# Batch 0 takes its gating logits in column groups with one softmax for four tiles, and ctx's maxima are spread one step sooner

## What was changed

Two things move. In TensorE's queue the spread of ctx's maxima goes in front of the low part of V's last chunk instead of behind it. In batch 0 `logit_products` goes away: nothing but the turning of y's tiles 2 and 3 is woven into the V products (three matmuls later in the weave than it was), and all four tiles' logits are made by `logit_groups(0)` during the attention product of batch 1, with one `take_lparts`, one exponential and one softmax. In VectorE's queue `softmax_down(0)` and `softmax_up(0)` now stand behind the first and the second `add_attn` of batch 1, and `weigh` of tiles 0 and 1 behind them.

```diff
@@ -130,7 +130,7 @@
             return (G[0], G[1], F[3], F[2])[t] if b == 0 else F[t]
 
         def logit_bank(b, t):
-            return (G[2] if b == 0 and t < 2 else G[3])[:, t * K:(t + 1) * K]
+            return G[3][:, t * K:(t + 1) * K]
 
         def turned_xq(t):
             return G[3][:, :].bitcast(F16).rearrange("p (a c s) -> p a c s", a=2, c=C)[:, t % 2]
@@ -236,10 +236,6 @@
             return 0 if b == 0 else C * (b + 1) if b == 1 else C * (b + 2)
 
 
-        def softmaxes(b, p=0):
-            return p + 1 if b == 0 else b + 2
-
-
         def xq_turns(b, h):
             return 16 * (b + h)
 
@@ -536,12 +532,12 @@
                                      bias=b1[:, e:e + 1], scale=wdown[:, 0:1]).then_inc(relu_ready, 1)
 
             def take_lparts(b):
-                act.wait_ge(lparts_ready, b)
+                act.wait_ge(lparts_ready, b + 1)
                 nc.scalar.activation(lparts[:, :], G[3][:, :], ACT.Copy).then_inc(lparts_out, 1)
 
-            def exp_low(b, p=0, tiles=slice(0, T)):
-                act.wait_ge(low_ready, softmaxes(b, p))
-                nc.scalar.activation(ex[:, tiles, :], low[:, tiles, :], ACT.Exp).then_inc(ex_ready, 1)
+            def exp_low(b):
+                act.wait_ge(low_ready, b + 1)
+                nc.scalar.activation(ex[:, :, :], low[:, :, :], ACT.Exp).then_inc(ex_ready, 1)
 
             def hi_z(b, t):
                 act.wait_ge(z_ready, T * b + t + 1)
@@ -616,10 +612,10 @@
             scaled_of(1, 1, 1)
             for e in range(C):
                 relu_half(0, 1, e)
-            exp_low(0, 0, slice(0, 2))
+            take_lparts(0)
+            exp_low(0)
             hi_z(0, 0)
             hi_z(0, 1)
-            exp_low(0, 1, slice(2, 4))
             scale_half(2, 0, 0)
             hi_z(0, 2)
             hi_z(0, 3)
@@ -819,26 +815,23 @@
                 dve.wait_ge(y_hi_ready, T * b + t + 1)
                 v.tensor_tensor(lo_of(y16, t), y_tile(b, t), hi_of(y16, t), ALU.subtract).then_inc(y_lo_ready, 1)
 
-            def softmax_down(b, p=0, tiles=range(T)):
-                dve.wait_ge(logits_ready, softmaxes(b, p))
-                n, here = len(tiles), slice(tiles[0], tiles[-1] + 1)
-                bank = G[2] if b == 0 and p == 0 else G[3]
-                lg = bank[:, tiles[0] * K:(tiles[-1] + 1) * K].rearrange("p (t k) -> p t k", k=K)
-                link(v.tensor_tensor(logit[:, here, :], lg, b2[:, :].unsqueeze(1).to_broadcast([P, n, K]), ALU.add))
-                join()
-                link(v.tensor_reduce(top[:, here], logit[:, here, :], AX.X, ALU.max))
-                join()
-                v.tensor_tensor(low[:, here, :], logit[:, here, :], top[:, here].unsqueeze(2).to_broadcast([P, n, K]),
+            def softmax_down(b):
+                dve.wait_ge(logits_ready, b + 1)
+                lg = G[3][:, 0:T * K].rearrange("p (t k) -> p t k", k=K)
+                link(v.tensor_tensor(logit[:, :, :], lg, b2[:, :].unsqueeze(1).to_broadcast([P, T, K]), ALU.add))
+                join()
+                link(v.tensor_reduce(top[:, :], logit[:, :, :], AX.X, ALU.max))
+                join()
+                v.tensor_tensor(low[:, :, :], logit[:, :, :], top[:, :].unsqueeze(2).to_broadcast([P, T, K]),
                                 ALU.subtract).then_inc(low_ready, 1)
 
-            def softmax_up(b, p=0, tiles=range(T)):
-                dve.wait_ge(ex_ready, softmaxes(b, p))
-                n, here = len(tiles), slice(tiles[0], tiles[-1] + 1)
-                link(v.tensor_reduce(tot[:, here], ex[:, here, :], AX.X, ALU.add))
-                join()
-                link(v.reciprocal(rtot[:, here], tot[:, here]))
-                join()
-                link(v.tensor_tensor(alpha[:, here, :], ex[:, here, :], rtot[:, here].unsqueeze(2).to_broadcast([P, n, K]),
+            def softmax_up(b):
+                dve.wait_ge(ex_ready, b + 1)
+                link(v.tensor_reduce(tot[:, :], ex[:, :, :], AX.X, ALU.add))
+                join()
+                link(v.reciprocal(rtot[:, :], tot[:, :]))
+                join()
+                link(v.tensor_tensor(alpha[:, :, :], ex[:, :, :], rtot[:, :].unsqueeze(2).to_broadcast([P, T, K]),
                                      ALU.mult))
                 join()
 
@@ -919,18 +912,16 @@
             to_grid(1, 1, 0)
             shift(1, 1, 1)
             to_grid(1, 1, 1)
-            softmax_down(0, 0, (0, 1))
-            softmax_up(0, 0, (0, 1))
+            add_attn(1, 0)
+            softmax_down(0)
+            add_attn(1, 1)
+            softmax_up(0)
             weigh(0, 0)
             weigh(0, 1)
-            add_attn(1, 0)
-            add_attn(1, 1)
             add_attn(1, 2)
             attn_moments(1, 0)
             add_attn(1, 3)
-            softmax_down(0, 1, (2, 3))
             attn_moments(1, 1)
-            softmax_up(0, 1, (2, 3))
             attn_moments(1, 2)
             attn_moments(1, 3)
             weigh(0, 2)
@@ -1062,8 +1053,6 @@
                 pe.wait_ge(xqT_landed[t // 2], xq_turns(b, t // 2))
                 if b == 1:
                     pe.wait_ge(relu_ready, C + 3)
-                    if t == 2:
-                        pe.wait_ge(low_ready, 1)
                 else:
                     pe.wait_ge(x1_ready, T * b + 1 if t == 3 else T * b)
                 attend_part(b, t, range(C), between).then_inc(attn_ready, 1)
@@ -1125,19 +1114,6 @@
                 three_pass(v_bank(b, t)[:, :], lambda c: yT[:, b % 2, c, rows], lambda c: yT[:, b % 2, C + c, rows],
                            lambda c: VT_hi[:, c, :], lambda c: VT_lo[:, c, :], between).then_inc(vy_ready, 1)
 
-            def logit_products(b, skip, per_step, tiles=range(T)):
-                for _ in range(skip):
-                    yield
-                pe.wait_ge(relu_ready, C if b == 0 and tiles[0] == 0 else chunks_before(b + 1))
-                for n, t in enumerate(tiles):
-                    for c in range(C):
-                        last = mm(logit_bank(b, t), hT[:, c, t * P:(t + 1) * P], W2[:, c, 0:K],
-                                  start=(c == 0), stop=(c == C - 1))
-                        if (t, c) == (tiles[-1], C - 1):
-                            last.then_inc(logits_ready, 1)
-                        if (n * C + c) % per_step == per_step - 1:
-                            yield
-
 
 
             def logit_groups(b):
@@ -1149,7 +1125,7 @@
                 last.then_inc(lparts_ready, 1)
                 for _ in range(4):
                     yield
-                pe.wait_ge(lparts_out, b)
+                pe.wait_ge(lparts_out, b + 1)
                 for t in range(T):
                     last = mm(logit_bank(b, t), lparts[:, t * P:(t + 1) * P], pick[:, :], start=True, stop=True)
                     if t == T - 1:
@@ -1163,8 +1139,9 @@
                 three_pass(F[t][:, :], lambda c: zT[:, t, c, :], lambda c: zT[:, t, E + c, :],
                            lambda c: UT_hi[:, c, :], lambda c: UT_lo[:, c, :]).then_inc(o_ready, 1)
 
-            def logits_and_turns():
-                yield from logit_products(0, 1, 2, (0, 1))
+            def turns():
+                for _ in range(8):
+                    yield
                 turn_y(2)
                 turn_y(3)
                 yield
@@ -1188,10 +1165,11 @@
             rest_of_weight(1, V_block, 0, VT_hi, vt_hi_ready, vt_rest)
             pe.wait_ge(amax_ready[0], 1)
             spread(G[0][:, 0:P], amax2[:, 0:1]).then_inc(amax_spread[0], 1)
-            for c in range(1, C):
+            for c in (1, 2):
                 rest_of_weight(1, V_block, c, VT_hi, vt_hi_ready, vt_rest)
             pe.wait_ge(amax_ready[1], 1)
             spread(G[1][:, 0:P], amax2[:, 1:2]).then_inc(amax_spread[1], 1)
+            rest_of_weight(1, V_block, 3, VT_hi, vt_hi_ready, vt_rest)
             pe.wait_ge(w_summed, C)
             for h in range(2):
                 spread(G[2][:, (2 + h) * P:(3 + h) * P], wsum[:, 2 + h:3 + h]).then_inc(wtop_spread, 1)
@@ -1225,13 +1203,13 @@
                 pe.wait_ge(x1_ready, t - 1)
                 attend_part(0, t, range(C)).then_inc(attn_ready, 1)
             hidden_part(0, 0, 3)
-            small = logits_and_turns()
+            small = turns()
             v_products(0, 0)
             v_products(0, 1, small)
             hidden_first(1)
             for e in range(1, C):
                 hidden_part(0, 1, e)
-            small = logit_products(0, 5, 1, (2, 3))
+            small = logit_groups(0)
             pe.wait_ge(cq_ready, 3)
             pe.wait_ge(xqT_landed[0], xq_turns(1, 0))
             for t in range(2):
```

## The program it belongs to

```python
def quant(a):                                   # one scale for the whole tensor
    s = 448.0 / max(abs(a).max(), 1e-12)
    return fp8_e4m3(clip(a * s, -448, 448)) / s

x  = x + tanh(g_xattn) * (quant(layernorm(x)) @ quant(ctx) + mask)
y  = layernorm(x)
h  = relu(y @ W1 + b1)
alpha = softmax(h @ W2 + b2, axis=-1)           # [4, 512, 8]
vx = einsum('krd,bsd->bskr', V, y)              # 8 experts of rank 64: 512 columns
x  = x + tanh(g_ffn) * einsum('bsk,kdr,bskr->bsd', alpha, U, vx)
```

## The kernel as it stood

| what | before |
|---|---|
| median of 3 runs | 208.19 us (208.09 to 208.55) |
| profiled execution: its time, its span | 206.51 us, 204.7 us |
| TensorE busy (matmul) | 177.7 us, 87% of the span |
| VectorE busy | 144.3 us, 71% |
| ScalarE busy | 111.4 us, 54% |
| GpSimd busy | 57.3 us, 28% |
| mean granted TensorE clock | 0.992 |
| chain that ended last, by engine | PE 67%, DVE 16%, DMA 7%, ACT 3% |

### One profiled run, no edit

The page is one execution under the profiler, slowest core; times in us unless marked ns, Lnnn a source line. Parts: engine busy times, 40 slices in busy tenths (PEclk is TensorE's granted clock), DMA queues, the critical chain, the costliest instruction groups (busy, mean ns, idle before and its releaser), DMA issues.

```text
span 204.7 us, 2912 instructions
## 1 busy us (share of the span) xinstructions
PE 177.7 (87%) x1062; PEld 104.5 (51%) x1062; DVE 144.3 (71%) x266; ACT 111.4 (54%) x155; POOL 57.3 (28%) x102
## 2 busy tenths in 40 slices
PE   1930447588999999989999999999999999999994
PEld 1300436577976887435884444444444444444443
DVE  1799999799968969889947868990786821006623
ACT  2299789799886642579579278112217701322200
POOL 4478869745400004220054410008041000000000
PEclk9999997999999999999999999999999999999999
DMA  6999999000042202379920058990007894000752
GB/s 218 360 388 390 386 360 161 0 3 0 2 54 51 54 0 39 63 112 194 242 75 0 0 103 172 241 206 0 0 0 94 154 220 152 0 3 18 137 154 102
DMA packets 50132, 25.12 MB, mean 123 GB/s; under 512 B 42821, under 2 KB 43077, under 8 KB 50117
## 3 DMA queue, kind: packets, MB, share of 16 engines
q1 hardware_dynamic: 50112, 24.93, 48.6%
q10 hardware_dynamic: 6, 0.01, 0.0%
HBM read 11.57 MB, written 4.19 MB: 77 GB/s over the span
## 4 chain that ended last, share of the span: by engine, by line
PE 67%; DVE 16%; DMA 7%; ACT 3%; issue 2%; SPq 2%; POOL 1%; DVEq 0%; POOLq 0%
PE prod L1015 17%; PE prod L1019 17%; PE prod L1017 17%; DMA x<-in_x 5%; PE side L1056 4%; PE prod L1045 2%; DMA zT<-z 2%; DVE amax L693 2%; DVE bn L774 2%; DVE bn L685 2%; DVE x L769 2%; PE side L1148 1%; ACT xn L459 1%; DVE cq L760 1%; DVE xq L760 1%
## 5 line engine op out<-in xcount | busy, mean ns | idle before, releaser
L407 POOL TENSOR_TENSOR x<-x,tmask 128x512 f32<-128x512 f32 x16 | 19.9, 1270 | 36.4 <-DVE cq L760 36.4
L1015 PE MATMUL prod<-yT,W_hi 128*128 128x256 f16 (+1 forms) x88 | 27.4, 311 | 0.0
L1017 PE MATMUL prod<-yT,W_hi 128*128 128x256 f16 (+1 forms) x88 | 27.4, 311 | 0.0
L1019 PE MATMUL prod<-yT,W_lo 128*128 128x256 f16 (+1 forms) x88 | 27.4, 311 | 0.0
L1015 PE MATMUL prod<-UT_hi,zT 128*128 128x512 f16 (+1 forms) x64 | 23.8, 372 | 0.6 <-DMA zT<-z 0.6
L1017 PE MATMUL prod<-UT_lo,zT 128*128 128x512 f16 (+1 forms) x64 | 23.8, 372 | 0.0
L1019 PE MATMUL prod<-UT_hi,zT 128*128 128x512 f16 (+1 forms) x64 | 23.8, 372 | 0.0
L1019 PE MATMUL prod<-VT_hi,yT 128*128 128x512 f16 x56 | 21.2, 379 | 0.0
L1015 PE MATMUL prod<-VT_hi,yT 128*128 128x512 f16 x56 | 21.2, 379 | 0.0
L1017 PE MATMUL prod<-VT_lo,yT 128*128 128x512 f16 x56 | 21.2, 379 | 0.0
L535 ACT ACTIVATE hT<-prod,b,wdown 128x512 f32<-128x512 f32 x8 | 6.2, 778 | 26.4 <-PE prod L1019 26.4
(11 more groups left out here) (163 smaller groups left out, 386.2 us busy)
## 6 DMA issues: line engine op xcount, KB each, us to landing
out<-x SPq DMA_DIRECT2D x15, 256.0 KB, 2.4
x<-in_x SPq DMA_DIRECT2D x6, 512.0 KB, 6.9
cx<-in_ctx SPq DMA_DIRECT2D x3, 1024.0 KB, 14.2
cx<-in_ctx SPq DMA_DIRECT2D x2, 512.0 KB, 8.5
hT<-in_L_ffn_W SPq DMA_DIRECT2D x1, 1024.0 KB, 12.0
x<-in_x SPq DMA_DIRECT2D x1, 1024.0 KB, 13.8
yT<-in_L_ffn_V SPq DMA_DIRECT2D x1, 1024.0 KB, 13.9
zT<-in_L_ffn_U SPq DMA_DIRECT2D x4, 256.0 KB, 9.3
```

Source lines behind the costliest of these rows:

```text
L407: g.tensor_tensor(xt, xt, tmask[:, b, :], ALU.add).then_inc(mask_added, 1)
L1015: mm(dst, a_hi(c), m_hi(c), start=(c == 0), stop=False)
L1017: mm(dst, a_hi(c), m_lo(c), start=False, stop=False)
L1019: last = mm(dst, a_lo(c), m_hi(c), start=False, stop=(c == 3))
```

## A guess before measuring

Up to about 39 us ctx's scale bounds; later z's wait, then TensorE to the end. The early spread gains 0.85 us, late weighing loses more: 208.2 + 2.2 = 210.4 us, between 208.8 and 212.0.

## Measured

Slower: a run takes 1.0% more time than it did.

The changed kernel takes 209.75 us (median of 20 runs, 208.75 to 211.44); the kernel before, run beside it, 207.71 us (206.99 to 208.75). The ratio is 1.0101, 95% interval 1.0082 to 1.0119: 2.0 us slower. The profiled execution has a span of 207.9 us, where the one before had 204.7.

The account below looks back on a forecast made before the run.

Parts of the forecast that it names:

- The direction: Whole kernel: slower by 2.2 us, at 210.4 us; chances 0.87 slower, 0.09 faster, 0.04 no change.
- the main cause: Batch 0's weighing, behind batch 1's attention product: waits for grouped logits, starting near 80.9 us instead of 76.99.
- the time of the logits and of the weighing: After batch 1's attention product starts at about 74.6 us: grouped logits at 79.0, weighing near 80.9.
- the early spread is worth 0.85 us: At ctx's scale: the spread comes about 0.85 us sooner, and VectorE's long run behind it starts that much earlier.
- taking eight small products out of the V products brings nothing: Tile 1's V products: TensorE saves about 1.4 us, little expected from it, since the second hidden half waits for y's low parts.
- what TensorE waits for, and how long: Behind V products ending near 84.8 us: TensorE waits some 3.4 us for z, landing at about 88.2 after a 4.6 us transpose.

## Review

### Why the prediction was right, and where only its sum was

The forecast was 210.4 us, 2.2 us over the 208.2 it started from; measured were 209.75 us, 2.0 us over the 207.71 of the kernel before. The direction and the main cause were right: tiles 0 and 1 are weighed too late, and the loss lies behind the attention product. That the total came so near is partly luck. The forecast had 3.1 us lost there and 0.85 won by the spread; the profiles show 2.24 and 0.84, which makes 1.4, and the other 0.6 us come from elsewhere.

**The main cause.** One softmax for four tiles can't begin before the grouped logits are done, and those need the last relu of batch 0 and the attention product around them. So VectorE weighs tiles 0 and 1 at 6.30 us after the start of batch 1's attention product, where it weighed them at 1.51 us when they had logits and a softmax of their own. What TensorE waits for next hangs on that. From the start of that attention product to batch 1's first hidden product the kernel before took 20.90 us and the changed one 23.14, 2.24 us more. Shown by taking and giving: with the small products and two softmaxes kept and only the weighing put behind the second softmax, the kernel took 210.31 us beside 207.33 (in its profile 0.7 us of that lie ahead of the stretch, where the clock fell), and that stretch 23.33 us; with the whole change kept and tiles 0 and 1 weighed by a tensor that is there early (which leaves the softmax out for them), it took 207.53 us beside 207.33, and the stretch 21.07 us. The grouped products and their copy by ScalarE thus cost little in that stretch, about 0.2 us (21.07 against 20.90).

**Right: the time of the logits and of the weighing.** The forecast had the logits 4.4 us and the weighing 6.3 us after the start of the attention product (79.0 and 80.9 against 74.6); the trace shows 4.43 and 6.30. The first was carried over from how the grouped logits ran in batch 1: the forecast put 3.3 us from the groups to the last pick, where the lines of batch 1 give 3.16 (108.10 to 111.26) and batch 0 then took 3.19, with the groups 1.24 us behind the start of the attention product instead of 1.1; the two small errors cancel. The second adds a softmax and one attention sum, 1.9 us by the forecast and 1.87 in the trace (80.78 to 82.65).

**Right: the early spread is worth 0.85 us.** The wait of VectorE between the maxima and the scale fell from 1.25 to 0.41 us in the profile. Alone, the early spread made the kernel 206.62 us beside 207.33 (ratio 0.9966, 0.9941 to 0.9992). The profile of the changed kernel hides it: ahead of it the maxima came 0.80 us later than in the profile before, and behind it the granted clock was 0.50 from 42 to 45 us, where it had been 1.00. Nothing shows the second to be an effect of the spread: with the spread alone the clock was 1.00 there, and a kernel whose program equals the one before up to 74 us had 0.79.

**Right: taking eight small products out of the V products brings nothing.** TensorE ended them earlier and then waited 1.04 us for the low parts of y, which VectorE makes only then. From ctx's scale to batch 1's attention product it took 36.9 us with the small products, and 37.0 without them in the one such kernel where the clock did not fall.

**Off: what TensorE waits for, and how long.** The forecast had the V products end without a wait and the o products wait 3.4 us for z, whose transpose was put at 4.6 us. The transposes landed in 3.0 to 3.2 us; 4.6 was the longest of four in the kernel before, and the forecast took it for the usual one. And the first wait was another: the fourth V product writes into the bank that held tile 3's attention product, and VectorE adds that out only behind the weighing, so TensorE stood for 1.7 us at the V product and then hardly at all for z (0.5 us at a weight load). The o products began 12.3 us after the start of the attention product (76.35 to 88.67), against 13.6 by the forecast (74.6 to 88.2) and 9.7 before (75.48 to 85.21): the transposes were forecast about 1.5 us too long, and the V product that was held up ended (88.67) at about the time at which the first z landed (issued at 85.37, so about 88.5). Counted from the start of the attention product, the third o product was forecast 3.1 us later than before (18.8 against 15.7); the stretch grew by 2.24. The dependence on the attention sum stood in the program and was missed. It is not what makes the loss: with all four sums ahead of the weighing the kernel took 211.05 us beside 207.55, the wait at the V product was gone, TensorE's products waited 2.5 us for z, and the stretch took 23.31 us. Both paths begin at the late softmax and are nearly equally long.

**Not foreseen, and open.** The loss behind the attention product and the gain of the spread make 2.24 - 0.84 = 1.4 us, and 2.0 were measured. In four of the five profiles of kernels with the grouped logits in batch 0 (one of them the whole change run again, another the kernel with the early tensor, which therefore does not show the spread's gain) the time from batch 1's first hidden product to the end was 0.7 to 1.2 us longer than before, with TensorE waiting 0.4 to 0.6 us for a transpose of y in batch 3; the first profile of the whole change does not show the wait, nor do the three kernels with small logits. The delay begins in SyncE's queue. With the softmax change alone, ScalarE and VectorE write batch 2's z and batch 3's y at the same moments as with the spread alone, within 0.02 us, counted from batch 1's first hidden product. But the issue of the third transpose of batch 2's z took 1.53 to 1.78 us in these four profiles and 1.44 in the first of the whole change, where it took 1.23 to 1.24 in the three kernels with small logits, and the transposes of y stand behind it. Why one issue takes longer was not tried, so it is not shown that the change brings it. Nor do the parts add up exactly: the softmax alone cost 3.7 us and the spread alone gained 0.7, while the whole change lost 2.0 in two sets of runs (ratios 1.0101 and 1.0086); that difference is about as large as the intervals together.

### What to carry to other kernels

Before small pieces of work are gathered into one, look at who uses the first piece's result, and when: here an early softmax for two tiles let VectorE, GpSimd and the DMA queue work on z while TensorE made the rest, and gathering it with the later two gave TensorE fewer small products and more to wait for. When an instruction moves in one engine's queue, list every instruction behind it that frees a buffer; a bank held for one attention sum was the wait that showed first. And take a transfer's usual time, with its spread over all its instances, not the one on the chain that ended last: here that was the longest of four (4.6 us, with a median of 3.3).

### What the runs showed of the hardware

The stretches in which TensorE's clock was lower differed from one execution to the next without any change of program ahead of them. From 42 to 45 us the granted clock was 1.00 in the kernel before and 0.79 in one with the same program up to 74 us; it was 0.50, the lower of its two levels (1.2 GHz) all through, in the whole change and 0.66 when that was run again. The idle time just ahead does not tell them apart: before the work that starts between 41.9 and 42.7 us TensorE had stood idle for 3.19 us in the kernel before, where the clock stayed up, and for 3.19 in the one with the same program, where it fell; for 2.07 us with the spread alone, where it stayed up, and for 2.07 in the whole change, where it fell. In the profiles where it fell between 42 and 48 us, the stage from the scale to batch 1's attention product took 37.5 to 37.8 us, and 36.9 to 37.0 where it did not: 0.5 to 0.9 us, about as much as the spread gained. Of 23 runs of the kernel before, five had a mean granted clock of 0.975 and took 207.74 to 209.42 us, and sixteen had 0.982 to 0.983 and took 206.87 to 207.97.

The Trainium skill's page "TensorE: Matmul & The Clock Gate" (Part 1) says that the number of matmuls at the lower clock at the start of a kernel differs from run to run. These runs show the like early on (from 28 to 32 us 1.00 in the kernel before, 0.76 in the one with the same program) and again, as above, at 42 to 48 us. A difference of 0.2 to 0.4% between two profiles of different kernels is therefore not yet an effect of the edit. The stage behind the attention product, counted from a common instruction, was one: 22.8 to 23.3 us with the late weighing, 20.8 to 21.1 without.
